# A selective-scan kernel on one core: side work laid in other steps, and y of a block added to the kept y by VectorE

## The edit

ScalarE copies y of a block to yT only where a block is the first of its tile for directions 0 and 2. In the others VectorE adds the bank to the kept yT in place, ahead of step 2 of the next block, and TensorE starts the bank afresh with no identity matmuls. hc has three buffers and not two, h three and not four; TensorE adds up two steps behind and not three. The product du (GpSimd) becomes a stage of its own (7), the turned copy becomes stages 8 and 9, and the side work is laid in other steps. The core of the diff:

```diff
 MT = MLP // 128
-X_SLOTS, O_SLOTS = 4, 2
+X_SLOTS, B_SLOTS, C_SLOTS = 3, 2, 3
 KIND = "DODODODO"
 D_N = [n for n, kind in enumerate(KIND) if kind == "D"]
-BEHIND = 3
+BEHIND = 2
 XR = 2 * NS + R
...
         h = sb("h", [128, X_SLOTS, L])
-        db = sb("db", [128, O_SLOTS, L])
-        hc = sb("hc", [128, O_SLOTS, L])
+        db = sb("db", [128, B_SLOTS, L])
+        hc = sb("hc", [128, C_SLOTS, L])
         sp_e = sb("sp_e", [128, L])
...
 
-        def chain(b, turned):
-            return (b, 0), (b + 1, 1, 2, 3), (b + 2, 5, 6), (b + 3, 4), (turned, 7)
-
         NEXT = ((("next rows",), ((42, 0), (43, 1), (44, 2), (45, 3), (46, 4))), (("next bt",), ((47, 0, 1),)))
-        PLAN_3 = planned((("delta", 0), chain(8, 17)), (("delta", 1), chain(19, 28)), (("delta", 2), chain(30, 39)), *NEXT)
-        FIRST_3 = planned((("delta", 1), ((24, 0, 1, 2, 3, 5), (25, 4, 6), (31, 7))),
-                          (("delta", 2), chain(32, 40)), *NEXT)
-        TURN_3 = planned((("turn", 0), ((14, 0), (15, 1))), (("turn", 1), ((25, 0), (26, 1))),
+        PLAN_3 = planned((("delta", 0), ((7, 0), (8, 1, 2, 3), (9, 5, 6), (10, 4), (11, 7), (17, 8, 9))),
+                         (("delta", 1), ((18, 0), (20, 1, 2, 3), (21, 5), (22, 4, 6), (24, 7), (28, 8), (29, 9))),
+                         (("delta", 2), ((30, 0), (31, 1, 2, 3), (32, 5, 6), (33, 4), (34, 7), (39, 9), (40, 8))), *NEXT)
+        FIRST_3 = planned((("delta", 1), ((24, 0, 1, 2, 3, 5), (25, 4, 6), (26, 7), (31, 8, 9))),
+                          (("delta", 2), ((32, 0), (33, 1, 2, 3), (34, 5, 6), (35, 4, 7), (40, 8, 9))), *NEXT)
+        TURN_3 = planned((("turn", 0), ((13, 0), (14, 1))), (("turn", 1), ((25, 0), (26, 1))),
                          (("turn", 2), ((36, 0), (37, 1))))
         PLAN_2 = planned((("rows",), ((1, 0), (2, 1), (3, 3), (4, 4))), (("bt",), ((5, 0), (6, 1))),
-                         (("delta", 0), ((8, 0, 1, 2, 3), (9, 4, 5, 6), (15, 7))),
-                         (("delta", 1), ((16, 0, 1, 2, 3), (17, 4, 5, 6), (23, 7))))
+                         (("delta", 0), ((8, 0, 1, 2, 3), (9, 4, 5, 6, 7), (15, 8, 9))),
+                         (("delta", 1), ((16, 0, 1, 2, 3), (17, 4, 5, 6, 7), (23, 8, 9))))
         TURN_2 = planned((("turn", 0), ((13, 0, 1),)), (("turn", 1), ((21, 0, 1),)))
...
                 bt(0, stage)
-            for stage in range(8):
+            for stage in range(10):
                 delta_of(0, 0, stage)
...
                          delta=lambda k, tile, stage: unit(("delta", k, tile), sum_done, k * T + tile + 1)
-                         if stage == 0 else unit(("duT", k, tile), duT_done, k * T + tile + 1) if stage == 7 else None,
+                         if stage == 0 else unit(("duT", k, tile), duT_done, k * T + tile + 1) if stage == 8 else None,
                          turn=lambda k, tile, stage: stage or unit(("turn", tile), turn_done, tile + 1))
...
                             .then_inc(delta_done.sem, 1)
+                    if stage == 7:
                         if i == 0:
...
                         e.wait_ge(row_loaded[0][n].sem, row_at(I, k, nh, 0, n))
-                    if i >= O_SLOTS:
-                        e.wait_ge(scan_done.sem, I.at(scan_done, earlier("O", s, O_SLOTS) + 1))
-                    e.tensor_tensor(out=db[0:P, i % O_SLOTS, :], in0=du[0:P, tile, :], in1=bc[0:P, 0, n, :],
+                    if i >= B_SLOTS:
+                        e.wait_ge(scan_done.sem, I.at(scan_done, earlier("O", s, B_SLOTS) + 1))
+                    e.tensor_tensor(out=db[0:P, i % B_SLOTS, :], in0=du[0:P, tile, :], in1=bc[0:P, 0, n, :],
                                     op=ALU.mult).then_inc(mul1_done.sem, 1)
...
                         e.activation(bank2(ST, P), bank2(ST, P), ACT.Ln).then_inc(ln_done.sem, 1)
-                    if stage == 7:
+                    if stage == 9:
                         e.wait_ge(st_full.sem, I.at(st_full, I.unit[("duT", k, tile)] + 1))
...
                     _, k, nh, tile, _ = place(T, g * NB)
+                    if nh or k % (K // 2):
+                        return
                     to = yT[:, :, 128 * tile:128 * tile + P]
-                    if I.closing and (k, nh) == (K - 1, NH - 1):
-                        to = x_next[:, :, P * tile:P * tile + P]
                     e.wait_ge(summed.sem, I.at(summed, (g + 1) * NB))
...
                         diagonal(blk + 1, q // 3, q % 3, 3)
-                    if n == 3 and g:
+                    if n == 2 and g:
                         evac(g - 1)
...
                 scans(T, step, rows=rows, bt=bt, delta=delta_of, turn=turn)
-                evac(K * NH * T - 1)
-
                 if I.closing:
...
 
+                def add_up(g):
+
+                    _, k, nh, tile, _ = place(T, g * NB)
+                    if not nh and k % (K // 2) == 0:
+                        return
+                    kept = yT[:, :, 128 * tile:128 * tile + P]
+                    to = kept
+                    if I.closing and (k, nh) == (K - 1, NH - 1):
+                        to = x_next[:, :, P * tile:P * tile + P]
+                    e.wait_ge(summed.sem, I.at(summed, (g + 1) * NB))
+                    e.tensor_tensor(out=to, in0=bank2(Y).rearrange("p (c d) -> p c d", c=TOK)[:, :, 0:P], in1=kept,
+                                    op=ALU.add).then_inc(y_evac.sem, 1)
+
                 def step(s):
+                    if s % NB == 2 and s > NB:
+                        add_up(s // NB - 1)
                     g, k, nh, tile, n = place(T, s)
...
                     e.wait_ge(mul1_done.sem, I.at(mul1_done, i + 1))
-                    e.tensor_tensor_scan(backward(pair, k), backward(pair, k), backward(db[0:P, i % O_SLOTS, :], k), 0.0,
+                    e.tensor_tensor_scan(backward(pair, k), backward(pair, k), backward(db[0:P, i % B_SLOTS, :], k), 0.0,
                                          ALU.mult, ALU.add).then_inc(scan_done.sem, 1)
...
                         e.wait_ge(row_loaded[1][n].sem, row_at(I, k, nh, 1, n))
-                    if i >= O_SLOTS:
-                        e.wait_ge(summed.sem, I.at(summed, earlier("O", s, O_SLOTS) + 1))
+                    if i >= C_SLOTS:
+                        e.wait_ge(summed.sem, I.at(summed, earlier("O", s, C_SLOTS) + 1))
                     e.wait_ge(scan_done.sem, I.at(scan_done, s + 1))
-                    e.tensor_tensor(out=hc[0:P, i % O_SLOTS, :], in0=pair, in1=bc[0:P, 1, n, :], op=ALU.mult)\
+                    e.tensor_tensor(out=hc[0:P, i % C_SLOTS, :], in0=pair, in1=bc[0:P, 1, n, :], op=ALU.mult)\
                         .then_inc(mul2_done.sem, 1)
...
                 scans(T, step, rows=idle, bt=idle, delta=delta_of, turn=idle)
+                add_up(K * NH * T - 1)
 
...
                         ins.then_inc(st_full.sem, 1)
-                    if stage == 7:
+                    if stage == 8:
                         st_taken(("duT", k, tile))
...
                     g, k, nh, tile, n = place(T, s)
-                    fresh = n == 0 and (k, nh) == (0, 0)
+                    fresh = n == 0 and (k, nh) != (K // 2, 0)
 
...
                         turned_in(lambda c: yT[0:P, c, 128 * tile:128 * tile + 128], True, False)
-                    elif n == 0 and not fresh:
-                        for half in range(2):
-                            e.matmul(ps[:, Y + half, :].rearrange("p (c d) -> p c d", c=4)[:, :, 0:P], ident[:, :],
-                                     yT[:, 4 * half:4 * half + 4, 128 * tile:128 * tile + P], start=True, stop=False,
-                                     skip_group_check=True)
                     last = n == NB - 1
...
                         e.wait_ge(mul2_done.sem, I.at(mul2_done, upto("O", s + 1)))
-                        src = hc[0:P, upto("O", s) % O_SLOTS, :]
+                        src = hc[0:P, upto("O", s) % C_SLOTS, :]
                     ins = turned_in(lambda c: src[:, 128 * c:128 * c + 128], fresh, last and not final)
```

## The computation

```python
xs = jnp.stack([x0, x1, x0[:, :, ::-1], x1[:, :, ::-1]], axis=1)   # K = 4 directions, L = 1024 tokens
delta = softplus(dts @ dt_w + dt_b)
h = exp(delta_t * A) * h + (delta_t * u_t) * B_t     # N = 16 states for each of 384 channels, token by token
y_t = sum_n(h * C_t)                                 # then y of the four directions is added up, + Ds * xs
```

## Where the time went without the edit

| what | value |
|---|---|
| device time, median of 3 runs (lowest, highest) | 31130.0 us (31124.78, 31146.97) |
| profiled execution: own time | 31145.76 us |
| profiled execution: span | 31143.7 us |
| mean granted TensorE clock | 0.872 |
| busy: VectorE (DVE) | 24236.4 us, 78% |
| busy: TensorE (PE) | 23477.2 us, 75% |
| busy: GpSimd (POOL) | 19748.6 us, 63% |
| busy: ScalarE (ACT) | 16378.4 us, 53% |
| identity matmuls, line 987 | 1431.9 us in 2784, mean 640 ns |
| chain that ended last, largest line | POOL db L498, 22% of the span |

### Profiler output for the unedited kernel

One profiled execution on the slowest core, in us unless ns is written; L12 is line 12 of the kernel. 1 busy time (PEld: TensorE's weight loads), 2 busy tenths in 40 slices (PEclk: granted clock), 3 DMA queues, 4 the chain that ended last, 5 costly groups with the idle time before them and its releaser, 6 DMA issues.

```text
span 31143.7 us, 403943 instructions
## 1 busy us (share of the span) xinstructions
PE 23477.2 (75%) x145280; PEld 19014.2 (61%) x145280; DVE 24236.4 (78%) x16592; ACT 16378.4 (53%) x23110; POOL 19748.6 (63%) x8397
## 2 busy tenths in 40 slices
PE   7777777777777777777777777777777777777767
PEld 5666566656665666566666666666656666666655
DVE  8777777777777777777777877877777777777778
ACT  5555555555555555555555555555555555555555
POOL 6666666666666666666666666666666666666667
PEclk8888888888888888888888888888888888888878
DMA  2222222121222212222222222222221222212222
GB/s 81 71 74 74 69 74 73 68 78 68 72 74 69 74 69 71 74 70 74 70 73 74 69 72 72 75 74 71 74 76 68 74 72 72 73 67 74 76 81 80
DMA packets 728962, 2272.24 MB, mean 73 GB/s; under 512 B 69665, under 2 KB 227866, under 8 KB 717510
## 3 DMA queue, kind: packets, MB, share of 16 engines
q1 hardware_dynamic: 726774, 2244.22, 21.0%
HBM read 2106.58 MB, written 140.51 MB: 72 GB/s over the span
## 4 chain that ended last, share of the span: by engine, by line
issue 37%; POOL 34%; PE 16%; DVE 7%; ACT 5%; DMA 1%; POOLq 0%; SPq 0%; DVEq 0%; ACTq 0%
POOL db L498 22%; POOL h L509 7%; POOL delta L479 3%; PE ps L1041 3%; PE ps L1047 2%; DVE ps L812 2%; PE ps L930 2%; PE ps L961 2%; PE ps L890 1%; PE ps L975 1%; PE ps L910 1%; PE ps L1028 1%; DVE h L807 1%; DVE delta L797 1%; POOL du L484 1%
## 5 line engine op out<-in xcount | busy, mean ns | idle before, releaser
L961 PE MATMUL ps<-bc,duT 128*128 128x128 f32 (+1 forms) x59392 | 8865.1, 312 | 4756.7 <-DVE h L807 4647.8
L509 POOL TENSOR_TENSOR h<-h,bc 128x1024 f32<-128x1024 f32 (+1 forms) x3712 | 8762.1, 2360 | 4822.6 <-DVE h L807 4822.6
L961 PEld LDWEIGHTS ps<-bc,duT 128*128 128x128 f32 (+1 forms) x59392 | 8197.6, 219 | 5399.2 <-DVE h L807 5248.7
L807 DVE TENSOR_TENSOR_SCAN h<-h,ps 128x1024 f32<-128x1024 f32 (+1 forms) x3712 | 8456.4, 2278 | 1094.0 <-PE ps L961 739.4
L812 DVE TENSOR_TENSOR_SCAN ps<-ps,db 128x1024 f32<-128x1024 f32 (+1 forms) x3712 | 8451.2, 2277 | 684.3 <-POOL db L498 681.9
L498 POOL TENSOR_TENSOR db<-du,bc 128x1024 f32<-128x1024 f32 (+1 forms) x3712 | 8772.1, 2363 | 6.6 <-POOL du L484 6.6
L678 ACT ACTIVATE ps<-delta,A 128x1024 f32<-128x1024 f32 (+1 forms) x3712 | 4143.6, 1116 | 8368.1 <-DVE hc L819 8364.3
L819 DVE TENSOR_TENSOR hc<-ps,bc 128x1024 f32<-128x1024 f32 (+1 forms) x3712 | 4545.9, 1225 | 929.5 <-PE ps L975 531.0
L678 ACT ACTIVATE h<-delta,A 128x1024 f32<-128x1024 f32 (+1 forms) x3712 | 4215.8, 1136 | 0.0
L975 PE MATMUL ps<-ident,h 128*128 128x128 f32 (+1 forms) x29696 | 4120.3, 285 | 96.4 <-POOL h L509 96.4
L975 PEld LDWEIGHTS ps<-ident,h 128*128 128x128 f32 (+1 forms) x29696 | 3627.5, 150 | 722.4 <-issue 608.7
(11 more groups left out here) (91 smaller groups left out, 16928.6 us busy)
## 6 DMA issues: line engine op xcount, KB each, us to landing
bc<-rows_parked SPq DMA_DIRECT2D x3456, 512.0 KB, 4.9
bc<-rows_parked SPq DMA_DIRECT2D x384, 384.0 KB, 4.8
z_parked<-bc SPq DMA_DIRECT2D x36, 1536.0 KB, 5.1
bc<-z_parked SPq DMA_DIRECT2D x36, 1536.0 KB, 8.1
x_between<-bc SPq DMA_DIRECT2D x72, 768.0 KB, 5.6
bc<-x_between SPq DMA_DIRECT2D x40, 768.0 KB, 4.9
x_next<-x_between SPq DMA_DIRECT2D x36, 768.0 KB, 4.7
rows_parked<-bcr SPq DMA_DIRECT2D x160, 128.0 KB, 5.1
```

The source lines that it names most:

```text
L509: e.tensor_tensor(out=h_, in0=h_, in1=bc[0:P, 1, n, :], op=ALU.mult).then_inc(mulc_done.sem, 1)
L807: e.tensor_tensor_scan(backward(h_, k), backward(h_, k), backward(pair, k), 0.0, ALU.mult, ALU.add).then_inc(scan_done.sem, 1)
L961: ins = e.matmul(ps[0:P, 2 * (s % 2) + c // 4, 128 * (c % 4):128 * (c % 4) + 128], duT[:, tile, 128 * c:128 * c + P], bc[:, 0, n, 128 * c: ...
```

## Expected

The prediction took VectorE to bound the kernel in the scan blocks. It summed +850 us of added work, -1350 us of gaps and +300 us of new wait to -200 us: 30930 us, between 30450 and 31500.

## Measured

Run time went up by 3.0%.

The changed kernel took 32069.51 us (median of 4 runs, 32025.27 to 32082.14), against 31127.39 us before: a ratio of 1.0299, 95% interval 1.0281 to 1.0317. It is slower by some 940 us; the forecast had 200 us faster, and the time lies above its range.

A forecast was written before the change was run, and what follows sets the result against it.

The forecast's parts named there:

- VectorE bounds the scans, and about 9% of their time are gaps: Scan blocks: VectorE is busy 100.76 of 110 us, then 107.75 of 120 us, leaving about 9% as gaps.
- What is added to VectorE costs its full length unless it falls into a gap: Scan blocks: additions to VectorE cost full length outside gaps; work leaving ScalarE or TensorE pays only where it ended a gap.
- The sum adds 850 us to VectorE: Sum into the kept y: 696 VectorE operations, each like the 1225 ns multiply into hc, about 850 us.
- Gaps worth 1350 us go: VectorE's waits ahead of hc, odd scan and even scan: 750, 350 and 250 us go, together some 1350 us.
- A new wait of 300 us ahead of the sum: Ahead of the even scan, the sum waits for the last block's final transposes: over 1 us in four of ten blocks.
- The strongest way to the other side: Gaps move from hc to the new sum and GpSimd's side work; half of 1350 us stays; 31600 us; slower 0.34.
- The one cost in the sum of the forecast beside the new wait: VectorE's added sum operations in 696 blocks, entered as +850 us.

## Looking back

### Why the prediction was wrong

**What made it slower.** Not the work added to VectorE, but waits that the change put into TensorE's program ahead of the matmuls that VectorE needs next. The main cause is that TensorE adds up two steps behind and not three. Set alone into a kernel that had only the sum moved, it raised 31231.69 to 31763.91 us, 532 of the 940 us of the change, and the wait of VectorE's even scan for TensorE rose from 713.3 to 1922.6 us. TensorE works through its program in order. At three behind, the scaled-B matmuls (they make delta*u*B) that the next even scan needs come before the transposes that start a new block of y; at two behind they come after, and those transposes wait for VectorE's sum (1784.8 us in all, 0.3 at three) and for GpSimd's product. VectorE, which bounds the kernel, then waits for the matmuls. The changed kernel has the same wait for the sum, 1066.4 us. In one such place TensorE idled 4.01 us, its granted clock was 0.50 of full speed afterwards, the matmuls took 3.62 us where they took 2.05 at three behind, and the even scan came 1.99 us late. Over the whole execution these matmuls took no longer on average (316 and 318 ns), so what costs is their place, far more than the clock. The Trainium skill, "TensorE: Matmul & The Clock Gate", section "Step-by-step: what each phase is for", has the order as a rule, "The MATMULs themselves stay in program order"; the trace agrees, as the matmuls in that place follow transposes whose bank came free late, and start 3.00 us after the end of the scan that they themselves wait for.

**The rest of the 940 us**, taken in this order, one change at a time: the sum on VectorE 102 us, the distance 532, the buffers (three of hc, three of h, with the first blocks' copies one step earlier) -74, the sum ahead of step 2 and not 3 141, the side work's new steps 239. The last is two stages placed badly, which give 530 us back when moved by one step each in the changed kernel, and others that by the difference gain some 290. They work in the same way. TensorE's delta matmuls of the next tile wait until ScalarE has copied duT out of their banks, its transposes of du wait for GpSimd (1076.0 us in all, and 551.1 before the change), and both hold up all behind them. Another order gives other shares: three steps behind in the finished change took 33645.35 us, since the sum ahead of step 2 then waits 2295.5 us. So it is shown that the distance costs 532 us with the old side work and the sum ahead of step 3, and not that putting it back would mend the changed kernel. Of what was undone by itself in that kernel, the two stages gave back most; its buffers were not set back by themselves.

Point by point:

- *VectorE bounds the scans, and about 9% of their time are gaps.* Right; the gaps were 9.6% after. *What is added to VectorE costs its full length unless it falls into a gap.* Nearly all of it fell into gaps, old ones or such as the same change had opened: with only the sum moved VectorE was busy 763.2 us more, and the span grew by 85.8 us.
- *The sum adds 850 us to VectorE.* Right in size: 836.2 us in 696 operations (7.7 us of it in the last blocks of the closing images).
- *Gaps worth 1350 us go: 750 ahead of hc, 350 ahead of the odd scan, 250 ahead of the even one.* This step failed. The first two gave 508.0 and 277.5 us. The third rose by 262.3 us. Its ScalarE part did go (339.9 us to nothing), and TensorE's part grew from 739.4 to 1348.9 us. Ahead of hc only 531.0 us had been put down to TensorE, so 750 was more than there was to gain. Nor was it the third hc buffer alone that freed hc: with two buffers and two steps behind the wait was 435.3 us, with three buffers and two behind 434.2, with three buffers and three behind 421.1. In these kernels either the shorter distance or the third buffer was enough. Ahead of the odd scan GpSimd's part fell as forecast and further (from 681.9 to 196.9 us), and a wait for ScalarE's exponential took part of its place (from 2.4 to 206.4 us). I took the gaps away one by one, by what had ended each, and did not follow TensorE's program, where the same change put new waits ahead of the scaled-B matmuls.
- *A new wait of 300 us ahead of the sum.* Mis-sized: it measured 945.3 us, and 24.2 more in the last blocks of the closing images. The mechanism, the last transposes behind the scaled-B matmuls, was right, but I counted about 1 us in four of ten blocks. The worst waits are 7.7 us, at the delta matmuls named above.
- *The strongest way to the other side: the gaps only move, and the time is 31600 us.* That is what happened. More than half of the recovery was lost, and the distance of two steps, which was in no term of the sum, made new gaps.
- *The one cost in the sum of the forecast beside the new wait, VectorE's added work.* It mattered little. The sum alone cost 102 us with 763.2 us of busy time: the removed copies and identity matmuls gave back waits of 300.2, 197.6 and 172.8 us ahead of VectorE's even scan, odd scan and multiply into hc, and the 194.2 us that the norm behind an image's scans had waited for the last copy went too. Against that stand 254.9 us of waits ahead of the sum. With the sum undone in the changed kernel it took 31991.01 us, 78 us less.

### What to carry to other kernels

When a change shortens a software distance ("add up two steps behind"), write the affected engine's program out in order for a few steps, and ask of every instruction ahead of the critical one whose result it waits for. Here work added to the bounding engine cost about an eighth of its length (102 of 822 us), since what it replaced had been ending that engine's waits, while a shifted index that adds no work at all cost 1.7%. A shorter distance and one more buffer freed the same wait here, so ask of each what it costs elsewhere; three hc buffers at the old distance, with the old side work, were not run. Distances, buffer counts and places of side work are tuned as one set, so undo each by itself, and in more than one kernel, before giving one of them the blame.

### What the runs showed of the hardware

- Where TensorE's clock falls in a wait, the work behind it takes longer too: after 4.01 us of idling the granted clock was 0.50 for the next 5.4 us, and 16 matmuls took 3.62 us. In the same place of the kernel at three steps behind it had idled 1.94 us, the clock was 1.00, and they took 2.05 us. The Trainium skill, "TensorE: Matmul & The Clock Gate", section "What's actually happening", gives the same two levels, 1.2 and 2.4 GHz, by how busy the engine has been; the trace agrees in this place.
- With a float32 operand of 128x1024 in PSUM, an add took VectorE 1220 ns (mean of 648), as much as a multiply (1225 ns), while ScalarE's copy of the same pair of banks took 1012 ns (mean of 864 in the kernel before).
